# TensorE's last eight tiles as a loop of two turns, with tile 60 loaded in lots and one inverse root for block 14 and tiles 60 and 61

**Profile.** One profiled execution on the slowest core, in us unless ns is written; L12 is line 12 of the kernel. 1 busy time (PEld: TensorE's weight loads), 2 busy tenths in 40 slices (PEclk: granted clock), 3 DMA queues, 4 the chain that ended last, 5 costly groups with the idle time before them and its releaser, 6 DMA issues.

```text
span 661.9 us, 11726 instructions
## 1 busy us (share of the span) xinstructions
PE 555.2 (84%) x5184; PEld 420.9 (64%) x5184; DVE 602.5 (91%) x415; ACT 75.8 (11%) x205; POOL 292.3 (44%) x368
## 2 busy tenths in 40 slices
PE   4598788799788998879888888987978988899797
PEld 4588556476555665556666655755655665579797
DVE  2998999999999999999999999999999999999995
ACT  3400000001010010101001010010101001011111
POOL 7714432425433244441435423354352445337762
PEclk9898889989889988989988899897999888999899
DMA  8999999999999999999999999999999999999995
GB/s 335 423 421 420 421 421 419 421 419 421 423 420 422 423 421 421 422 423 421 422 422 422 421 423 423 421 422 421 423 420 422 422 421 421 422 422 418 411 401 182
DMA packets 42204, 273.07 MB, mean 413 GB/s; under 512 B 5824, under 2 KB 7744, under 8 KB 10816
## 3 DMA queue, kind: packets, MB, share of 16 engines
q0 software_dynamic: 38720, 268.45, 97.7%
q1 hardware_dynamic: 3072, 4.16, 1.8%
q10 hardware_dynamic: 384, 0.07, 0.1%
HBM read 270.57 MB, written 2.10 MB: 412 GB/s over the span
## 4 chain that ended last, share of the span: by engine, by line
PE 42%; DMA 39%; POOL 9%; DVE 5%; issue 4%; POOLq 0%; ACT 0%
DMA ring<-in_adj_dram,quarter 39%; PE acc L338 34%; POOL ring L501 9%; DVE ring L459 5%; PE acc L343 5%; PE acc L351 1%; PE rows_ps L358 1%; POOL quarter L494 0%; PE late_ps L364 0%; PE h_ps L364 0%; POOLq L65 0%; ACT sum_t L289 0%; DVE late_normed L455 0%; POOL ident L516 0%; DVE late_stats L449 0%
## 5 line engine op out<-in xcount | busy, mean ns | idle before, releaser
L459 DVE STREAM_TRANSPOSE ring<-ring 128x2048 f32<-128x2048 f32 (+1 forms) x270 | 588.5, 2192 | 51.6 <-DMA ring<-in_adj_dram,quarter 49.5
L338 PE MATMUL acc<-ring,h 128*64 128x256 f32 x3584 | 451.9, 403 | 88.7 <-DVE ring L459 88.7
L338 PEld LDWEIGHTS acc<-ring,h 128*64 128x64 f32 x3584 | 310.8, 145 | 202.7 <-DVE ring L459 95.1
L501 POOL DMA_INDIRECT ring<-in_adj_dram,quarter x244 | 230.9, 947 | 340.3 <-PE acc L338 274.3
L343 PE MATMUL acc<-ring,h 128*64 128x128 f32 x1024 | 61.5, 277 | 4.2 <-DVE ring L459 4.2
L343 PEld LDWEIGHTS acc<-ring,h 128*64 128x64 f32 x1024 | 58.7, 139 | 5.1 <-issue 4.7
L273 ACT ACTIVATE sum_t<-acc,bias_col 128x256 f32<-128x256 f32 x22 | 10.4, 474 | 246.2 <-PE acc L338 246.2
L562 POOL DMA_INDIRECT ring<-in_adj_dram,piece x32 | 30.5, 953 | 9.5 <-issue 9.5
L245 ACT COPY rows_sb<-rows_ps 128x128 f32<-128x128 f32 x30 | 8.0, 266 | 210.6 <-PE rows_ps L358 210.6
L351 PEld LDWEIGHTS acc<-x_t,ident 128*64 128x64 f32 x256 | 26.7, 176 | 6.9 <-issue 4.1
L351 PE MATMUL acc<-x_t,ident 128*64 (+1 forms) x256 | 27.0, 263 | 0.0
(11 more groups left out here) (36 smaller groups left out, 44.5 us busy)
## 6 DMA issues: line engine op xcount, KB each, us to landing
ring<-in_adj_dram,quarter POOLq DMA_INDIRECT x244, 17.4
ring<-in_x_dram SPq DMA_DIRECT2D x1, 2048.0 KB, 7.8
out_dram<-x_t SPq DMA_DIRECT2D x8, 128.0 KB
out_dram<-x_t SPq DMA_DIRECT2D x28, 32.0 KB
ring<-in_adj_dram,piece POOLq DMA_INDIRECT x32, 21.6
out_dram<-late_normed SPq DMA_DIRECT2D x3, 32.0 KB, 2.6
w<-in_L_gnn_W_dram ACTq DMA_DIRECT2D x2, 16.0 KB, 7.1
out_dram<-late_normed ACTq DMA_DIRECT2D x1, 32.0 KB, 1.5
```

Source lines behind the costliest of these rows:

```text
L338: return nc.tensor.matmul(bank(2 * i)[e * F:(e + 1) * F, 0:2 * P], h[:, chunk, :], rows, start=(chunk < 2), stop=(chunk >= CHUNKS - 2))
L459: return nc.vector.transpose(at, at)
L501: pool.indirect_dma_start(ring[:, s, n % RING, :], None, adj_quarters, bass.IndirectOffsetOnAxis(ap=quarter[:, j:j + 1], axis=0),).then_in ...
```

**Old kernel.**

| what | value |
|---|---|
| median time | 663.62 us |
| the profiled execution's own time | 663.67 us |
| its span | 661.9 us |
| DMA read from HBM | 270.57 MB, 412 GB/s over the span |
| VectorE busy | 602.5 us (91%) |
| TensorE busy (matmul) | 555.2 us (84%) |
| GpSimd busy | 292.3 us (44%) |
| ScalarE busy | 75.8 us (11%) |

**Task.**

```python
# x: 8192 x 64, adj: 8192 x 8192 (fp32, read once: 268 MB), W: 64 x 64, b: 64
def _L0_gnn_ref(input, adj, W, b):
    h = input @ W
    out = adj @ h + b
    return out
x = _layernorm(x + _L0_gnn_ref(x, adj, W, b), axis=-1)      # eps 1e-5, no scale, no shift
```

**Patch.** Tiles 56 to 59 and 60 to 63 become two turns of one hardware loop on TensorE. For that, tiles 60 to 63 lie in the places of 56 to 59 and wait for those tiles (four before, not five), tile 60 comes in two lots, tile 63 in lots of 1024, 512 and 512 columns, and the waits take their counts from the turn. GpSimd computes one inverse root over six columns, for block 14 and tiles 60 and 61, where there was a chain of four small operations for each of the two tiles. ScalarE issues two of the eight late stores of blocks 7 to 14 and the stores of tiles 60 and 61.

```diff
-    LOTS = {TILES - 3: (1024, 1024), TILES - 2: (1024, 1024), TILES - 1: (512, 512, 512, 512)}
+    LOTS = {TILES - 4: (1024, 1024), TILES - 3: (1024, 1024), TILES - 2: (1024, 1024), TILES - 1: (1024, 512, 512)}
+    WIDE = TPB + POOLED
+    ACT_STORES = 2
+        kept = [(b, j) for b in range(KEPT, LAST, TOGETHER) for j in range(TPB)]
+        def place_of(n):
+            return n % RING if n < END else (n - TPB) % RING
+        def columns(b):
+            return WIDE if b == LAST - 1 else TPB
...
 # sync
-            for t in range(POOLED):
-                sp.wait_ge(late_applied, t + 1)
-                sp.dma_start(out_tile[t], late_normed[:, t, :]).then_inc(last_stored, 16)
-            for b in range(KEPT, LAST, TOGETHER):
-                store(b, TOGETHER)
+            for b, j in kept[:len(kept) - ACT_STORES]:
+                sp.wait_ge(normed_ready, b + TOGETHER)
+                sp.dma_start(out_v[j][:, b:b + TOGETHER], normed[j:P:TPB, b:b + TOGETHER]).then_inc(stored, 16)
...
 # scalar, after the sums of tile t of the last block
                 elif b == LAST and t == 1:
                     normalise(LAST - 2)
-                    tile_apply(0)
+                elif b == LAST and t == 2:
                     normalise(LAST - 1)
-                elif b == LAST and t == 2:
-                    tile_apply(1)
+                    for late in range(POOLED):
+                        tile_apply(late)
+                    for late in range(POOLED):
+                        act.wait_ge(late_applied, late + 1)
+                        act.dma_start(out_tile[late], late_normed[:, late, :]).then_inc(last_stored, 16)
+                    for s in range(SPT):
+                        act.wait_ge(lot_landed[TILES - 1, len(LOTS[TILES - 1]) - 1][s], 16)
+                    for first, j in kept[len(kept) - ACT_STORES:]:
+                        act.wait_ge(normed_ready, first + TOGETHER)
+                        act.dma_start(out_v[j][:, first:first + TOGETHER],
+                                      normed[j:P:TPB, first:first + TOGETHER]).then_inc(stored, 16)
...
 # tensor, in place of the straight code for tiles 56 to 63
+            with nc.Fori(0, 2, 1, engines=[ENG.PE]) as late:
+                for t in range(TPB):
+                    first, last_n = PAIRED + t, END + t
+                    ahead = PAIRED - 2 if t == 0 else first - 1
+                    pe.wait_ge(sum_left, ahead + late * (last_n - 1 - ahead))
+                    for k, at, width, lot in lots(last_n):
+                        whole = (first + 1) * SPT
+                        pe.wait_ge(part_turned, whole + late * (lot_turns[last_n, k] - whole))
+                        for chunk in range(at // SQ, (at + width) // SQ):
+                            last = multiply(last_n, chunk, lot[:, :, (chunk * SQ - at):(chunk * SQ - at + SQ)])
+                            if chunk == 1:
+                                add_x(bank(last_n)[:, 0:P], (LAST - 1) * VPT + late * VPT, t)
+                            elif chunk == 8 and t > 0:
+                                pe.wait_ge(sum_left, (LAST - 1) * TPB + t + late * TPB)
+                                tile_to_rows(t - 1)
+                            elif chunk == 24 and t < HALF:
+                                half = PAIRS - 2 + t + late * HALF
+                                pe.wait_ge(rows_left, half)
+                                to_rows(half)
+                    last.then_inc(tile_done, 1)
+            pe.wait_ge(sum_left, TILES)
             tile_to_rows(TPB - 1)
...
 # vector
-                    if (n, k) == (TILES - 2, 0):
+                    if (n, k) == (END, 1):
+                        row_stats(LAST - 2)
+                    elif (n, k) == (TILES - 2, 0):
                         row_shift(LAST - 2)
...
-                    elif (n, k) == (TILES - 1, 2):
+                    elif (n, k) == (TILES - 1, 1):
                         tile_moments(2)
...
 # gpsimd
             for n in LOTS:
-                pool.wait_ge(tile_done, done_with(n - RING))
+                pool.wait_ge(tile_done, done_with(n - TPB))
...
-                    if (n, k) == (TILES - 1, 0):
+                    if (n, k) == (END, 1):
+                        block_rstd(LAST - 3)
+                    elif (n, k) == (TILES - 1, 0):
                         block_rstd(LAST - 2)
             block_rstd(LAST - 1)
-            for t in range(TPB):
+            pool.drain()
+            for t in range(POOLED, TPB):
```

More of the change, by code:

```diff
@@ L90, in gnn_residual_layernorm @@
         stats = sb("stats", [P, TPB, 6])
[L91 to L96, removed]
+        moments = sb("moments", [P, WIDE, 2])
+        rstd = sb("rstd", [P, 2, WIDE])
+        shift = sb("shift", [P, 2, WIDE])
+        eps = sb("eps", [P, WIDE])
+        minus_half = sb("minus_half", [P, WIDE])
+        var_eps = sb("var_eps", [P, 2, WIDE])
         late_stats = sb("late_stats", [P, TPB, 6])
@@ L100, in gnn_residual_layernorm @@
         late_rstd = sb("late_rstd", [P, TPB])
-        late_scaled = sb("late_scaled", [P, POOLED])
-        late_shift = sb("late_shift", [P, POOLED])
-        minus_one = sb("minus_one", [P, POOLED])
         acc = [pb(f"acc{i}", [P, ROWS]) for i in range(3)]
@@ L119, in gnn_residual_layernorm @@
         part_turned = sem("part_turned")
-        lot_turned = sem("lot_turned")
         tile_done = sem("tile_done")
@@ L141, in gnn_residual_layernorm @@
         late_rstd_ready = sem("late_rstd_ready")
-        late_scaled_ready = sem("late_scaled_ready")
-        late_shift_ready = sem("late_shift_ready")
         late_applied = sem("late_applied")
@@ L158, in lots @@
             for k, width in enumerate(LOTS[n]):
-                yield k, at, width, ring[:, :, n % RING, at:at + width]
+                yield k, at, width, ring[:, :, place_of(n), at:at + width]
                 at += width
@@ L167, in gnn_residual_layernorm @@
         lot_turns = {}
+        assert END == LAST * TPB
         for n, widths in LOTS.items():
             for k, width in enumerate(widths):
-                lot_turns[n, k] = max(lot_turns.values(), default=0) + SPT // subs(n, k)
+                lot_turns[n, k] = max(lot_turns.values(), default=END * SPT) + SPT // subs(n, k)
         def wraps(i):
@@ L188, in _ @@
             sp.dma_start(x_sb, x.rearrange("(p m) k -> p m k", m=XP)).then_inc(x_landed, 16)
-            def store(b, blocks):
-                sp.wait_ge(normed_ready, b + blocks)
+            for b in range(KEPT):
+                sp.wait_ge(normed_ready, b + 1)
                 for j in range(TPB):
[L192 to L196, removed]
-            for t in range(POOLED):
-                sp.wait_ge(late_applied, t + 1)
-                sp.dma_start(out_tile[t], late_normed[:, t, :]).then_inc(last_stored, 16)
+                    sp.dma_start(out_v[j][:, b:b + 1], normed[j:P:TPB, b:b + 1]).then_inc(stored, 16)
             for s in range(SPT):
                 sp.wait_ge(lot_landed[TILES - 1, len(LOTS[TILES - 1]) - 1][s], 16)
-            for b in range(KEPT, LAST, TOGETHER):
-                store(b, TOGETHER)
+            for b, j in kept[:len(kept) - ACT_STORES]:
+                sp.wait_ge(normed_ready, b + TOGETHER)
+                sp.dma_start(out_v[j][:, b:b + TOGETHER], normed[j:P:TPB, b:b + TOGETHER]).then_inc(stored, 16)
             sp.wait_ge(late_normed_ready, TPB - POOLED)
             sp.dma_start(out_tile[TPB - 1], late_normed[:, TPB - 1, :]).then_inc(last_stored, 16)
-            sp.wait_ge(stored, (KEPT + (LAST - KEPT) // TOGETHER) * TPB * 16)
+            sp.wait_ge(stored, (KEPT * TPB + len(kept)) * 16)
             sp.wait_ge(last_stored, TPB * 16)
@@ L255, in tile_apply @@
             def tile_apply(t):
-                act.wait_ge(late_shift_ready, t + 1)
+                act.wait_ge(shift_ready, LAST)
+                i, at = (LAST - 1) % 2, TPB + t
                 nc.scalar.activation(late_normed[:, t, :], late_ps[t][:, 0:F], ACT.Identity,
-                                     bias=late_shift[:, t:t + 1], scale=late_rstd[:, t:t + 1]
+                                     bias=shift[:, i, at:at + 1], scale=rstd[:, i, at:at + 1]
                                      ).then_inc(late_applied, 1)
@@ L362, in tile_to_rows @@
             def tile_to_rows(t):
-                pe.wait_ge(sum_left, LAST * TPB + t + 1)
                 nc.tensor.matmul(late_ps[t][:, 0:F], sum_t[:, LAST % 2, t * P:(t + 1) * P],
@@ L391, in _ @@
                     take_pair(i, like)
[L392 to L415, removed]
-                                tile_to_rows(t - 1)
[L417 to L420, removed]
@@ L443, in row_shift @@
                     dve.wait_ge(normed_ready, b - 1)
-                nc.vector.scalar_tensor_tensor(shift[:, i, :], moments[:, :, 0], -1.0, rstd[:, i, :],
+                cols = columns(b)
+                nc.vector.scalar_tensor_tensor(shift[:, i, 0:cols], moments[:, 0:cols, 0], -1.0, rstd[:, i, 0:cols],
```

(34 more changed lines are left out.)

**Forecast.** DMA was taken to set the pace, with TensorE and VectorE level with it in the last 40 us; 663.6 - 0.5 us, with a few tenths given back by narrower packets, made 663.3 us, range 662.2 to 665.1.

**Effect.** The kernel now needs 0.61% more time.

The changed kernel takes 667.58 us (median of 6 runs, 666.25 to 668.72) against 663.87 us (6 runs, 662.62 to 664.48): ratio 1.0061, 95% interval 1.005 to 1.0071, slower by about 3.7 us. The profiled execution took 667.71 us, with a span of 665.9 us.

A forecast was written before the change was run, and what follows sets the result against it.

The forecast's parts named there:

- no measurable change as the likeliest case: Whole kernel: time within 0.2% of the kernel before, chance 0.60, against 0.18 for faster and 0.22 for slower.
- The later release of places: GpSimd's issues: costs nothing, as its last issue moves from 640.85 to about 644 us, still ahead of its data.
- The single root and the stores on ScalarE: GpSimd's root and ScalarE's stores: off the end's path, costing a few tenths of a us at most.
- TensorE's idle 2.56 us: TensorE before tile 60: the idle goes, perhaps the slow stretch too; up to 4 us there, little reaching the end.
- 0.5 us of gain at the end: TensorE at tile 63: starting at 648.9 us instead of about 649.4, it ends at 656.8 instead of 657.3 us.
- The 7.9: TensorE at tile 63: us needed in the kernel before, from about 649.4 to 657.3, assumed unchanged.
- The few tenths for narrower packets: DMA transfers: narrower packets give back a few tenths of the 0.5 us gained.
- The way to end slower that was named: TensorE before tile 63: idles over 2 us, clock falls, tile takes some 2 us more, 665.0 us; slower overall: chance 0.22.
- The price of 2 us: TensorE at tile 63 after a clock fall: some 2 us more, as tile 60 took 9.9 us against 7.9.
- The jump of the loop: TensorE at tile 60: the jump back may cost a microsecond or two, which the slack absorbs.

**Why the prediction was wrong.**

Forecast: 663.3 us, with no measurable change as the likeliest case. Measured: 667.58 against 663.87 us, slower by 0.61%.

The main cause is a wait of VectorE that the forecast did not have. VectorE turns tile after tile in program order, and between tiles 58 and 59 it computes the shift of block 12, which needs the inverse root from GpSimd. GpSimd too works in program order. The kernel before had that root ready at 600.4 us, 3.0 us ahead of VectorE's need at 603.4, behind four DMA issues of tile 60. The change delayed it in two ways: the issues of tile 60 start only when tile 56 is done (GpSimd idles 3.05 us there, where 0.30 us lie between issues otherwise), and they are eight instead of four, at 1.25 us each, 5 us more. Another 1.8 us came from further ahead: the issues of tile 59 began at 591.2 us and not at 589.4. In the profiles of the six variants, straight code or loop, they began anywhere from 589.5 to 592.5 us, so whether the change has a part in this is open. Together the root was ready 9.6 us later, at 610.0 us, and VectorE stood for 6.7 us. Its last turn ended at 658.1 instead of 653.9 us, TensorE ended 4.0 us later (661.3 instead of 657.3 us), and the 4.6 us behind that stayed as they were. With the root moved ahead of tile 60's issues and all else of the change kept, the kernel took 664.03 us, 0.07% from the kernel before (interval -0.02% to 0.17%). In the kernel before, that root alone moved behind tile 61's eight issues cost 1.0% (670.11 us). So the cause is shown from both sides.

Step by step:

- The later release of places was put at nothing, since GpSimd's last issue would move from 640.85 us to about 644 us, still ahead of its data. This is the step that failed. As to the transfers it was right: the last issue began at 645.4 us, and VectorE's waits for DMA from 560 us on did not grow (3.7 us before, 2.2 after, and 2.7 with the root moved ahead, where no long stand hides them). But only the DMA issues were followed on GpSimd's list; the small operation behind them, and the engine waiting for it, were not. The diff named it: `block_rstd(LAST - 3)` behind lot 1 of tile 60.
- The single root and the stores on ScalarE were put off the end's path, a few tenths at most. This held for the root over six columns (1.36 us, and nobody waited for it) and for the stores: from TensorE's end to the end of the span 4.6 us passed in both.
- With tile 60 in lots TensorE's idle 2.56 us before it were to go, with 0.5 us of gain at the end: tile 63 begun at 648.9 us and taking 7.9. In the changed kernel the idle did not go; it moved to tile 59 and grew to 4.17 us, behind VectorE's wait. With the root moved ahead it did go, but two terms of the sum were off. The first 1024 columns of tile 63 were turned at 649.2 us, and the tile took 8.2 us from its first matmul (649.25 us) to its end (657.4 us). The 7.9 had been read from a start at about 649.4 us in the kernel before; its matmuls, laid beside those of the variant with the root moved ahead, put the start at about 649.1. So TensorE ended 0.1 us later than before, and nothing was gained.
- The few tenths for narrower packets were not measured apart. With the root moved ahead all of the rest of the change came to 0.2 us, within the noise.
- The way to end slower that was named: TensorE, no longer behind, idles over 2 us before tile 63, the clock falls, and the tile takes some 2 us more. The idle did come, 2.31 to 2.45 us, in four variants: the change with the root ahead of tile 60's issues or between its two lots, and the kernel before with tile 60 in lots and tile 63 in three, with the root ahead of or behind tile 60's issues. The last 110 matmuls of tile 63 took 6.33 us in three of these profiles and 7.47 us, at a lower granted clock, in the second, where the tile took 1.6 us more. Of the 40 times of these variants 14 lie 1 to 2 us above the rest of their variant, which fits, but only that one profile shows the clock. The price of 2 us was too high by its own rows as well: counted from first matmul to the first of the next tile, tile 60 had taken about 9.5 us against 8.2 for tile 63, not 9.9 against 7.9, and 663.3 + 2 would be 665.3 and not 665.0 us. It is not what made the change slower: in the changed kernel itself TensorE waited 0.21 us before tile 63.
- The jump of the loop, feared for a microsecond or two, left no pause in the trace.

Why 6.7 us of wait cost 4 and not 6.7: data kept landing while VectorE stood, and it turns a piece in 2.28 us (9.13 us for four in a row) where one lands in 2.49, so it catches up. The runs measure how much. A wait of 3.9 us (kernel before with lots for tiles 60 and 63 as in the change, root behind tile 60's issues, places released as before) moved VectorE's end by 0.6 us and the time by 0.1 us. A wait of 6.7 us moved the end by 3.9 us (against the same kernel with the root ahead), one of 8.8 us by 6.3. So about 2.5 to 3.3 us can be made up by the end, and every microsecond beyond is lost. The eight issues alone would have fitted in; the later release on top of them did not. The later release by itself, without the lots, was not measured.

The Trainium skill, "Perfetto Trace Analysis", section on the per-instruction lifecycle, says that a wait for a semaphore falls outside the window that the profiler reports for an instruction. This trace agrees: the shift's own row is 0.16 us long, and its wait of 6.70 us stands only in the idle time before it.

**What to carry to other kernels.**

When a diff adds instructions to an engine's list or delays them, follow every later item on that list to whoever waits for it, the cheapest too: here one root of 1 us held up VectorE, on whose last turn the end of the kernel hung. Price the issue slots: in the kernel before, adding four issues for tile 60 with tile 63 left in four lots cost 4.3 us in the same way at block 14 (1.3 us of it, in the profile, by TensorE's lower clock after the wait), and four fewer for tile 63 gave about 3 us of it back. And measure the slack: a stall of an engine that is slightly faster than its supplier is free up to what it can make up by the end, about 3 us here, and costs in full beyond.

**What the runs showed of the hardware.**

- An indirect DMA issue holds GpSimd for 0.94 to 0.96 us (1.01 to 1.03 us in a few rows) and comes every 1.25 us, for pieces of 2048, 1024 and 512 columns alike, so halving the lots doubles GpSimd's time per byte. The Trainium skill, "DMA: Bandwidth & Descriptors", section on SWDGE vs HWDGE vs iDMA, says that for DMAs issued from GpSimd the descriptors are computed by software on that engine; the trace agrees in that these issues take busy time there, 0.95 us each.
- After equal idle times of 2.36 us before tile 63 TensorE's granted clock stayed full in one profile and fell in another (1.00 and 0.86 from 650 to 662 us; the last 110 matmuls took 6.33 and 7.47 us). In part of that stretch the second ran at the lower level of 1.2 GHz. So in these runs the same idle led once to the lower level and once not.
- A power over 128x6 elements took GpSimd 1.36 us, over 128x4 1.04 us and over 128x1 0.55 us: the one operation over six columns costs 0.8 us less than the three that it replaces (1.04 + 2 x 0.55).
